# Edge attention with its stages in another order, and an LSTM with 256 steps written out and its preparation taken off GpSimd

## What was changed

In the attention the work of a group is spread over more passes. TensorE does the sums of group i, then the look-up of group i + 2, then the transposes of group i + 3. VectorE does the products of group i, the additions of group i - 1, the scores of group i + 1 and the one-hots of group i + 3; ScalarE's exponential of group i + 1 follows the scores. Products, sums and additions now signal and wait tile by tile rather than group by group, and the gather's buffers are freed by the same per-tile count.

```diff
-        DEEP = 4
+        DEEP, AHEAD = 4, 3
...
-        def gather(e, slot, table, free, got):
+        def gather(e, slot, table, free, got, each=1):
 
             for i in range(NG):
                 if i >= DEEP:
-                    e.wait_ge(free, i - DEEP + 1)
+                    e.wait_ge(free, (i - DEEP + 1) * each)
...
-                    gather(e, rows, gat_d, s4_msg, s4_got)
+                    gather(e, rows, gat_d, s4_msg, s4_got, G)
...
+                    def weigh(i, q):
+                        e.wait_ge(s4_z[3], i + 1)
+                        s.activation(msg[q % 2][:, :, D:MW], z[q % 2][:, :, :], ACT.Exp).then_inc(s4_exp, 1)
+
                     def body(i, q, first, last):
                         if first:
-                            flip(i, q)
+                            for n in range(AHEAD):
+                                flip(n, n)
+                            weigh(i, q)
                         if not last:
-                            flip(i + 1, (q + 1) % DEEP)
-                        e.wait_ge(s4_z[3], i + 1)
-                        s.activation(msg[q % 2][:, :, D:MW], z[q % 2][:, :, :], ACT.Exp).then_inc(s4_exp, 1)
+                            weigh(i + 1, (q + 1) % DEEP)
+                        if not over(i, AHEAD):
+                            flip(i + AHEAD, (q + AHEAD) % DEEP)
                     groups(e, body)
...
-                    def look(i, q):
-                        blocks = blocks_of(e, regs, i)
+                    def turn_hot(i, q):
                         e.wait_ge(s4_hot, i * G + G)
+                        if not early(i, 2):
+                            e.wait_ge(s4_hotT, i - 1)
                         for j in range(G):
                             ins = nc.tensor.transpose(bT[q % 2][:, j * P:(j + 1) * P], hot[q][:, j, :], ident[:, :])
                         ins.then_inc(s4_T, 1)
+
+                    def look(i, q):
+                        blocks = blocks_of(e, regs, i)
                         e.wait_ge(s4_hotT, i + 1)
                         if not early(i, 2):
...
                     def body(i, q, first, last):
                         if first:
-                            look(i, q)
-                        if not last:
-                            look(i + 1, (q + 1) % DEEP)
-                        e.wait_ge(s4_msg, i + 1)
-                        if not first:
-                            e.wait_ge(s4_acc, i * G)
+                            turn_hot(0, 0)
+                            turn_hot(1, 1)
+                            look(0, 0)
+                            look(1, 1)
+                            turn_hot(2, 2)
                         for j in range(G):
-                            ins = m(bS[j][:, 0:MW], hot[q][:, j, :], msg[q % 2][:, j, :], start=True, stop=True)
-                        ins.then_inc(s4_sum, 1)
+                            e.wait_ge(s4_msg, i * G + j + 1)
+                            if not first:
+                                e.wait_ge(s4_acc, (i - 1) * G + j + 1)
+                            m(bS[j][:, 0:MW], hot[q][:, j, :], msg[q % 2][:, j, :], start=True, stop=True).then_inc(s4_sum, 1)
+                        if not over(i, 2):
+                            look(i + 2, (q + 2) % DEEP)
+                        if not over(i, AHEAD):
+                            turn_hot(i + AHEAD, (q + AHEAD) % DEEP)
                     groups(e, body)
...
-                    def mark(i, j, q):
-                        v.tensor_scalar(hot[q][:, j, :], iota_row[:, :], lo(i, j), None, ALU.is_equal).then_inc(s4_hot, 1)
+                    def mark(i, q):
+                        for j in range(G):
+                            v.tensor_scalar(hot[q][:, j, :], iota_row[:, :], lo(i, j), None, ALU.is_equal).then_inc(s4_hot, 1)
 
                     def take(i, j, first, blocks):
+                        e.wait_ge(s4_sum, i * G + j + 1)
                         if not (first and j == 0):
                             e.wait_ge(s4_acc, i * G + j)
                         b = blocks[j]
                         v.tensor_tensor(blk(acc, b), blk(acc, b), bS[j][:, 0:MW], ALU.add).then_inc(s4_acc, 1)
 
-                    for i in range(2):
-                        for j in range(G):
-                            mark(i, j, i)
-
-                    def body(i, q, first, last):
+                    def score(i, q):
                         p = q % 2
-                        if not first:
-                            blocks = blocks_of(e, regs, i - 1)
                         look = bL[p][:, 0:G * 8].rearrange("p (g f) -> p g f", g=G)
                         arrived(e, s4_got, i, q)
                         e.wait_ge(s4_look, i + 1)
-                        if not early(i, 2):
-                            e.wait_ge(s4_sum, i - 1)
-
                         v.tensor_tensor(z[p][:, :, :], look[:, :, 0:NHEAD], rows[q][:, :, D:MW], ALU.add).then_inc(s4_z[0], 1)
                         e.wait_ge(s4_z[0], i + 1)
                         v.scalar_tensor_tensor(z[p][:, :, :], z[p][:, :, :], 0.2, z[p][:, :, :], ALU.mult, ALU.max).then_inc(s4_z[1], 1)
...
-                        if not (isinstance(i, int) and i >= NG - 2):
-                            for j in range(G):
-                                mark(i + 2, j, (q + 2) % DEEP)
+
+                    for i in range(AHEAD):
+                        mark(i, i)
+                    score(0, 0)
+
+                    def body(i, q, first, last):
+                        p = q % 2
+                        if not first:
+                            blocks = blocks_of(e, regs, i - 1)
                         e.wait_ge(s4_exp, i + 1)
                         hr, hm = (t[:, :, 0:D].rearrange("p g (h f) -> p g h f", h=NHEAD) for t in (rows[q], msg[p]))
                         for j in range(G):
-                            ins = v.tensor_tensor(hm[:, j, :, :], hr[:, j, :, :],
-                                                  msg[p][:, j, D:MW].rearrange("p (h o) -> p h o", o=1).to_broadcast([P, NHEAD, FH]), ALU.mult)
-                        ins.then_inc(s4_msg, 1)
+                            v.tensor_tensor(hm[:, j, :, :], hr[:, j, :, :],
+                                            msg[p][:, j, D:MW].rearrange("p (h o) -> p h o", o=1).to_broadcast([P, NHEAD, FH]), ALU.mult).then_inc(s4_msg, 1)
                         if not first:
-                            e.wait_ge(s4_sum, i)
                             for j in range(G):
                                 take(i - 1, j, early(i, 2), blocks)
+                        if not last:
+                            score(i + 1, (q + 1) % DEEP)
+                        if not over(i, AHEAD):
+                            mark(i + AHEAD, (q + AHEAD) % DEEP)
```

```diff
-            U = 8
-
-            PHASES = [2, 2, 2, 2, 2, 2, 1, 1, 1, 1]
-            assert sum(PHASES) * U == P and len(PHASES) == GATES + 2
-
-            def run(e, t0, u0, times, r, step):
-
-                with e.Fori(0, times) as i:
-                    for j in range(U):
-                        step(t0 + (i * U + j), i * U + (u0 + j), r)
-
-            def run_block(e, b, r, step, after):
-
-                start = 0
-                for phase, times in enumerate(PHASES):
-                    run(e, b * P + start, start, times, r, step)
-                    start += times * U
...
-            def all_blocks(e, step, begin, chunk, ready):
...
+
+            def all_blocks(e, step, aside, begin):
+
+                aside(0, 0, None)
                 with e.Fori(0, NB // 2) as i:
                     for r in range(2):
                         b = i * 2 + r
-                        ready(b)
-                        run_block(e, b, r, step, after(i * 2 + (r + 1), 1 - r))
-                ready(NB - 1)
-                run(e, (NB - 1) * P, 0, LAST // U, 0, step)
-                for u in range(LAST // U * U, LAST):
-                    step((NB - 1) * P + u, u, 0)
+                        begin(b, r)
+                        for u in range(P):
+                            step(b, u, r)
+                            aside(i * 2 + (r + 1), 1 - r, u)
+                begin(NB - 1, 0)
+                for u in range(LAST):
+                    step(NB - 1, u, 0)
 
...
+            AT_X, FIRST, EVERY = 4, 8, 14
+
+            def chunk_at(u):
+
+                n, k = divmod(u - FIRST, EVERY)
+                return (n, k) if 0 <= n < GATES else (None, None)
+
+            def parts(b, n, j):
+
+                return (b * GATES + n) * 3 + j
...
-                    def step(t, u, r):
+                    def step(b, u, r):
+                        t = b * P + u
...
+                    def part(b, r, n, j):
+                        e.wait_ge(l5_left, parts(b, n, j + 1))
+                        s.activation(xp[r][:, j, :, n], bPr[n % 2][:, 0:P], ACT.Copy).then_inc(l5_xp, 1)
+
+                    def aside(b, r, u):
+                        if u is None:
```

(150 more changed lines are left out.)

23 lines of the change are left out of this document (2 added, 21 removed).

## The computation

```python
def _layernorm(x, axis=-1, eps=1e-05):
    m = jnp.mean(x, axis=axis, keepdims=True)
    v = jnp.var(x, axis=axis, keepdims=True)
    return (x - m) / jnp.sqrt(v + eps)

# x (6250, 256) f32; src, dst, edge_weight (100000,); 4 heads of 64; LSTM of 256 over 6250 rows
def _L0_gnn_ref(x, edge_index, W, a_l, a_r):
    N = x.shape[0]
    H, F = (a_l.shape[1], a_l.shape[2])
    h = (x @ W).reshape(N, H, F)
    al = jnp.sum(a_l * h, axis=-1)
    ar = jnp.sum(a_r * h, axis=-1)
    row = edge_index[0]
    col = edge_index[1]
    e = jax.nn.leaky_relu(al[row] + ar[col], negative_slope=0.2)
    m = jax.ops.segment_max(e, row, num_segments=N)
    ex = jnp.exp(e - m[row])
    denom = jax.ops.segment_sum(ex, row, num_segments=N)
    alpha = ex / denom[row]
    msg = alpha[:, :, None] * h[col]
    out = jax.ops.segment_sum(msg, row, num_segments=N)
    return out.reshape(N, H * F)

def _lstm(x, W_ih, W_hh, b_ih, b_hh):
    x_proj = jnp.einsum('btd,gd->btg', x, W_ih) + b_ih + b_hh
    h0 = jnp.zeros((x.shape[0], W_hh.shape[1]), x.dtype)
    c0 = jnp.zeros_like(h0)
    def step(carry, xp):
        h, c = carry
        gates = xp + h @ W_hh.T
        i, f, g, o = jnp.split(gates, 4, axis=-1)
        c = jax.nn.sigmoid(f) * c + jax.nn.sigmoid(i) * jnp.tanh(g)
        h = jax.nn.sigmoid(o) * jnp.tanh(c)
        return ((h, c), h)
    _, hs = jax.lax.scan(step, (h0, c0), jnp.swapaxes(x_proj, 0, 1))
    return jnp.swapaxes(hs, 0, 1)

edge_index = jnp.stack([src, dst])
x = x + _L0_gnn_ref(_layernorm(x), edge_index, L0_gnn_W, L0_gnn_a_l, L0_gnn_a_r)
x = x + _L0_ffn_ref(_layernorm(x)[None], ...)[0]   # the LSTM, then a scan over its rows
x = x + _L1_gnn_ref(_layernorm(x), edge_weight, ...)   # weighted sum over edges
x = x + _L1_ffn_ref(_layernorm(x)[None], ...)[0]   # 8 experts, two per row
```

## Where the time went without the edit

| what | before |
|---|---|
| median time of 3 runs | 20513.14 us (20510.56 to 20518.92) |
| profiled execution, its time / its span | 20513.94 us / 20512.0 us |
| TensorE (PE) busy | 14090.1 us, 69% |
| VectorE (DVE) busy | 11338.9 us, 55% |
| ScalarE (ACT) busy | 6500.4 us, 32% |
| GpSimd (POOL) busy | 4512.4 us, 22% |
| granted TensorE clock, mean | 0.628 |
| stretch 2600 to 4500 us: clock, PE busy | 0.63, 1124.65 us of 1900 |
| stretch 4500 to 16000 us: clock, PE busy | 0.50, 8586.98 us of 11500 |
| instruction queues (q8, q14) | 19.87 MB in 1213 packets, 5.85 MB in 715 |

### One profiled run, no edit

How to read it: one execution, slowest core, us unless ns; L and a number is a source line. 1 busy time by engine, 2 the same in 40 slices (tenths; PEclk the granted TensorE clock), 3 DMA queues, 4 the chain that set the end, 5 groups by cost and what they waited for, 6 DMA issues and landing times. The chain is left out here.

```text
span 20512.0 us, 677580 instructions
## 1 busy us (share of the span) xinstructions
PE 14090.1 (69%) x240013; PEld 10985.6 (54%) x240014; DVE 11338.9 (55%) x66806; ACT 6500.4 (32%) x36185; POOL 4512.4 (22%) x5452
## 2 busy tenths in 40 slices
PE   0219866647777777777777777777777774556898
PEld 0103355536666666666666666666666662333344
DVE  7318755556666666666666666666666666443222
ACT  0019800013333333333333333333333331001111
POOL 1777644421111111111111111111111100770000
PEclk9999966655555555555555555555555556777999
DMA  0000022210000000000000000000000000330000
GB/s 21 13 5 2 12 61 61 60 28 2 2 2 2 2 2 2 2 2 2 2 2 2 2 2 2 2 2 2 2 2 2 2 1 24 105 106 9 4 3 4
DMA packets 176406, 290.96 MB, mean 14 GB/s; under 512 B 88243, under 2 KB 118287, under 8 KB 173967
## 3 DMA queue, kind: packets, MB, share of 16 engines
q0 software_dynamic: 131664, 225.03, 4.3%
q1 hardware_dynamic: 42814, 40.21, 0.6%
HBM read 242.27 MB, written 22.75 MB: 13 GB/s over the span
## 5 line engine op out<-in xcount | busy, mean ns | idle before, releaser
L899 PE MATMUL bank<-xp,ident_b 128*128 (+1 forms) x25000 | 3084.5, 187 | 2670.1 <-DVE gate_in L957 2534.1
L885 PE MATMUL bank<-h_parts,w_lo 128*128 128x1 f16 x100000 | 4520.2, 166 | 464.6 <-DVE h_parts L969 453.4
L957 DVE TENSOR_REDUCE gate_in<-bank 128x2 f32<-128x10 f32 x25000 | 3369.5, 166 | 2588.6 <-PE bank L891 2584.3
L891 PE MATMUL bank<-h_parts,w_hi 128*128 128x2 f16 x100000 | 4206.3, 166 | 10.6 <-DVE h_parts L972 9.4
L899 PEld LDWEIGHTS bank<-xp,ident_b 128*128 128x128 bf16 x25000 | 2275.3, 107 | 3508.3 <-issue 2540.0
L885 PEld LDWEIGHTS bank<-h_parts,w_lo 128*128 128x128 f16 x100000 | 3641.8, 105 | 613.0 <-DVE h_parts L969 588.3
L891 PEld LDWEIGHTS bank<-h_parts,w_hi 128*128 128x128 f16 x100000 | 3633.5, 104 | 16.7 <-DVE h_parts L972 13.3
L815 ACT ACTIVATE sig_f<-gate_in 128x2 f32<-128x2 f32 x6250 | 1273.5, 204 | 6673.7 <-DVE gate_in L957 6673.7
L856 POOL CAST xp<-xf 128x128 bf16<-128x128 f32 x784 | 594.3, 758 | 10741.3 <-ACT xf L833 10675.3
L969 DVE TENSOR_TENSOR h_parts<-sig_o,tan_c 128x2 f16<-128x2 f32 x6250 | 1079.4, 173 | 1687.2 <-ACT tan_c L823 1687.2
L821 ACT ACTIVATE sig_o<-gate_in 128x2 f32<-128x2 f32 x6250 | 1270.3, 203 | 662.4 <-DVE gate_in L957 128.6
(11 more groups left out here) (259 smaller groups left out, 15028.0 us busy)
## 6 DMA issues: line engine op xcount, KB each, us to landing
ar_e<-ar_table,SE POOLq DMA_INDIRECT x832, 2.2
rows<-gat_table,SE POOLq DMA_INDIRECT x832, 2.8
fe<-feat_table,SE POOLq DMA_INDIRECT x832, 2.7
sorted_edges<-B POOLq DMA_INDIRECT x782, 2.1
gat_table<-hrow SPq DMA_DIRECT2D x49, 130.0 KB
feat_table<-B SPq DMA_DIRECT2D x1, 6272.0 KB, 19.7
X<-in_x SPq DMA_DIRECT2D x1, 6144.0 KB
out<-X SPq DMA_DIRECT2D x12, 512.0 KB
```

Source lines behind the costliest of these rows:

```text
L885: m(bG[n][:, h * SUMS:h * SUMS + 1], w_lo[:, k, n * KD + h, :], h_parts[:, k, 0:1], start=False, stop=False, skip_group_check=True)
L891: ins = m(bG[n][:, h * SUMS:h * SUMS + 2], w_hi[:, k, n * KD + h, :], h_parts[:, k, :], start=False, stop=k == KD - 1, skip_group_check=True)
L899: m(bG[n][:, 0:KD * SUMS].rearrange("p (h c) -> p c h", c=SUMS)[:, 2:SUMS, :], ident_b[:, :], xp[r][:, :, bass.ds(u, 1), n * KD:(n + 1) * ...
L957: v.tensor_reduce(gate_in[:, n, :], bG[n][:, 0:KD * SUMS].rearrange("p (h c) -> p h c", c=SUMS), AX.X, ALU.add).then_inc(summed[n], 1)
```

## On the chip

Change in run time: -4.4%.

The changed kernel takes 19601.75 us (median of 4 runs, 19600.51 to 19602.56) against 20513.47 us before (4 runs, 20510.56 to 20518.92): a ratio of 0.9555, with an interval from 0.9539 to 0.9572, 912 us less.

What follows compares the result with a forecast made beforehand. The prediction took a ring across engines to bound the attention and a four-engine chain per step the LSTM. It summed 20513 - 500 (attention) - 250 (LSTM) to about 19760 us, range 19480 to 20080 us.

Steps and rivals of the forecast that it cites:

- A ring through scores, exponential, products, sums and additions: Attention: work of neighbouring groups forms a ring, so a group takes 8.8 us though no engine fills that.
- its cut: Attention: scores one pass early, one-hots three, and sums waiting for their own tile alone cut the ring.
- The attention's term, 500 us: Attention: 208 groups gain 2.4 us each, from 8.8 to about 6.4 us a group, 500 us.
- what is left is TensorE's work plus the loading of its block registers, about 6.4 us a group: Attention after the cut: TensorE sets the pace at about 6.4 us a group, VectorE somewhat below it.
- the 5.9 us of TensorE's work: Attention: TensorE's work per group from the profile before, (507.4 + 172.8 + 120.7) / 136 = 5.9 us.
- The 0.5 us for registers: Attention: loading of TensorE's block registers, counted on top of its 5.9 us to give about 6.4 us a group.
- The LSTM's term, 250 us: LSTM: about 350 us recoverable from written-out steps and the split off GpSimd, less a little for block copies; counted 250 us.
- The undisturbed step of 1.93 us: LSTM: an undisturbed step, a chain through four engines, takes 1.94 us and the change leaves it as it is.
- the new pieces: LSTM: the added pieces lie in ScalarE's idle 1.08 us a step and behind TensorE's last product.
- the excess of 0.06 us a step: LSTM: steps average 1.994 us against 1.94 undisturbed; only this excess is recoverable, 6250 times 0.055, about 350 us.
- The way to the other side, code that streams in too slowly: LSTM: written-out code streams in slower than TensorE issues; 0.2 us a step costs 1250 us, about 21260 us; slower 0.11.

## Afterwards

### Why the prediction was right, and which term was too small

**The main cause.** 667 of the 912 us come from the attention, and most of them from one point of order: on ScalarE the exponential of a group stood behind a copy that waited, through TensorE's transposes, for the sums of the group before. With the exponential alone moved ahead of that copy, the attention fell from 1820 to 1247 us, the kernel from about 20515 to 19941 us; with it alone moved back in the changed kernel, the attention rose from 1153 to 1687 us.

**A ring through scores, exponential, products, sums and additions bounds the attention: right in kind, vague in place.** The prediction named the ring, but put its cut on scores and one-hots coming earlier and on sums that wait for their own tile alone; that the exponential moved on ScalarE it did not say. With the sums, products and additions waiting per group again the attention took 1171 us instead of 1153, so the tile signals are worth 18 us; with the exponential moved but neither them nor the deeper look-ahead it took 1247, so the deeper look-ahead of the other engines is worth 75 us on top of the exponential. A higher clock gives about the same in another way: with the exponential moved, nothing looked ahead further and two unneeded products a group, which raised the clock from 0.74 to 0.93, it took 1174 us.

**The attention's term, 500 us: 667 measured.** The step that failed is "what is left is TensorE's work plus the loading of its block registers, about 6.4 us a group". It took the 5.9 us of TensorE's work from the trace before as fixed. They were measured at a granted clock of 0.65, a mean of the two levels of 1.2 and 2.4 GHz, in a stage where TensorE kept stopping for the others. With the ring cut the clock rose to 0.85, TensorE's work fell to (490.9 + 174.0 + 105.7) / 161.5 = 4.8 us a group, and the group took 5.57 us. The 0.5 us for registers stand in no row; the idle time of kind "issue" ahead of the look-up was 0.1 us a group after the change. Two runs show the part of the clock. In the old order, two products nobody needs, put where TensorE waited, raised the clock to 1.00 and took 401 us off the attention. In the new order the same two products raised the clock from 0.85 to 1.00 and changed the attention by 0.2 us: there TensorE is no longer on the path. That VectorE sets the pace there is read from its rows (busy 730 of 900 us) and was not tested. The two effects do not add up: order alone gives 573 us, clock alone 401, both 646. The Trainium skill's page "TensorE: Matmul & The Clock Gate", section "HAM oscillation — how this bites in real kernels", describes a matmul kernel in which TensorE's waits for DMA bring its clock down, so that the work after each wait runs slower. This case agrees that the work after the waits runs slower, 646 ns for a product of the sums at 0.65 and 393 ns at 1.00; its waits are for VectorE.

**The LSTM's term, 250 us: 247 measured, in part by luck.** The undisturbed step of 1.93 us stayed, as predicted, and the new pieces found room: ScalarE's copy of 0.73 us fits into its 1.08 us of idle time. The prediction took most of the excess of 0.06 us a step as gained and did not say what it was made of. In the trace before it is 352 us: 102 at the jumps back of the loop of 256 steps, 190 in steps in which GpSimd prepares the next inputs, 60 in others. After the change 105 are left, 89 of them at the jumps, which the prediction did not name. What a jump costs changes with code elsewhere: the changed LSTM took 12181 to 12244 us in three kernels that differ in the attention alone, so that against the 12434 us before, the gain lies anywhere from 190 to 253 us.

With the steps written out and the preparation left on GpSimd the LSTM took 12389 us, 46 less, of which 39 at the jumps and 6 elsewhere. The other 201 us come with the rest of the LSTM's change, whose parts (splitting off GpSimd, the buffer for h, the pieces after single steps) were not tried one by one. The traces give a likely reason for most of them: GpSimd's subtractions of 0.52 us stretched a VectorE product on the step's chain from 0.16 to as much as 0.40 us, and VectorE's products and scans lasted 163 us longer in all than at their median, 8 us after the change. The Trainium skill's page "SBUF — State Buffer", section "Who interferes with whom", says that a VectorE instruction with two SBUF inputs contends with a GpSimd instruction that reads SBUF. The trace agrees for GpSimd's subtraction and for its copy of 256 columns (a product took 0.55 us beside it). Under a cast of 0.75 us only the products that began in its first 0.13 us were stretched, to 0.18 to 0.29 us; those that began between 0.2 and 0.6 us after its start took 0.15 to 0.17.

**The way to the other side, code that streams in too slowly: no.** It was priced at 0.2 us a step. The instruction queues did carry more, 30.56 + 8.09 MB against 19.87 + 5.85, but of the 6249 steps of the changed LSTM 6128 lie within 0.03 us of 1.934. What is paid is a stall at the end of the loop, 3.9 us of lost time on average every 256 steps; before it was 4.4 us, also every 256 steps.

**The total.** 667 + 247 = 914 us, against 912 measured and 750 predicted; the time of 19602 us lies in the range of 19480 to 20080, 158 us below the value named, because the attention's term was 167 us too small.

### What to carry to other kernels

An in-order engine with little to do can still close a ring: look for an instruction whose inputs have long been ready (here the scores, 3.8 us before the exponential) and ask what stands ahead of it in its own queue. Before counting on an engine's busy time as the floor of a cut ring, look at the clock it was measured at: TensorE's work per group fell from 5.9 to 4.8 us when the ring was cut. And look at what GpSimd does beside a chain of short VectorE products even where GpSimd itself is nearly idle: here its subtractions and a plain copy each held such a product until they were done.

### What was unexpected of the hardware

Adding 414 unneeded products to the kernel before made it 420 us faster (20095 against 20515 us), since the granted clock of the stretch went from 0.65 to 1.00; TensorE's busy time in 900 us stayed nearly the same, 579 and 587 us. So did the time in which it neither multiplied nor loaded weights, 318 and 309 us; its longest single stop went from 2.65 to 1.68 us. What of this the clock answers to is not shown: with the exponential alone moved, the stops were shorter still (182 us in all, 1.60 us the longest), and the clock was 0.74.

Code that was not touched got 56 us slower (LSTM 12244 against 12188 us) when instructions were added in an earlier stage: TensorE's stall at the turn of the loop of 256 steps went from 5.3 to 7.6 us. Why the length of that stall changes was not tried, nor why, with the steps written out and GpSimd still at work, VectorE paused for some 0.3 us about every 32 steps in front of the write of h, 65 us in all, which the changed kernel does not show.
